# Threshold search on GpSimd: the order of two steps, and the engine that settles the ranks

## The chip, the core and the metric

The kernel runs on one core of a Trainium2 chip, as one program. The core has a matrix engine (TensorE, PE in the profile; its weight loads are PEld), a vector engine (VectorE, DVE), an engine for activation functions (ScalarE, ACT), a general engine (GpSimd, POOL) and an engine that issues transfers (SyncE, SP). Each works through a queue of its own in the order in which it was written; they meet through semaphores. The metric is the device time of one execution in microseconds, as the median of several runs.

## The reference

Two transformer layers over 2048 tokens of 128 features, with residual sums between them: windowed attention (16 heads), a mixture of 16 experts, a sparse attention (16 heads of 8 features, in which each row of scores keeps its 64 largest) and a second mixture of experts. The change touches the third part:

```python
attn = jnp.einsum('bhqd,bhkd->bhqk', q, k) / math.sqrt(DK)
dense = jnp.einsum('bhqk,bhkd->bhqd', jax.nn.softmax(attn, axis=-1), v)
_, idx = jax.lax.top_k(attn, TOPK)           # TOPK = 64 of T = 2048
...
attn_sp = jnp.where(keep, attn, jnp.float32(-1000000000.0))
sparse = jnp.einsum('bhqk,bhkd->bhqd', jax.nn.softmax(attn_sp, axis=-1), v)
gate = jax.nn.sigmoid(alpha_head)[None, :, None, None]
out = gate * dense + (1.0 - gate) * sparse
```

## The kernel before

The kernel doesn't sort. For every row of scores it looks for a threshold that lies between the 64th and the 65th largest of 2048 scores; a later stage applies it. `find_thresholds` does this for 16 heads x 16 tiles of 128 rows, so for 256 tiles, t = 16h + i. A tile goes through these stages:

- TensorE computes its scores into four PSUM banks (`fill_scores`, L1017: four matmuls of 512 columns), and VectorE copies them to a ring of four SBUF buffers `s` (`move`, L1118, the copy at L1122).
- ScalarE counts how many scores lie above a threshold, with a Sign activation and its sum over the row, three times: `count0` (L1071) with a first guess, `count1` (L1079) with the second threshold `b1`, `count2` (L1085) with the third, `nt0`; the last one writes the signs out as well.
- GpSimd computes the thresholds from the counts: `step1` (L1190, four instructions) makes `b1` from `count0`, `step2` (L1200, ten instructions) makes the third threshold from `count0` and `count1`. Each instruction of 128x1 elements waits for the one before it (the helper `do`, L1175), so all `tensor_tensor` stand at L1181 and nearly all `tensor_scalar` at L1184.
- TensorE computes the scores a second time into the other four banks, with everything above the third threshold pushed far down (`fill_near`, L1024: per bank a matmul over ones at L1030, one over the signs at L1034 and one of scores at L1013). The first kind waits until VectorE has read the bank for the tile before (`near_read`), the second until `count2` is done.
- VectorE takes the eight largest of each eighth of the row (`largest`, L1125, MAX8 at L1130) and from these 64 candidates the sixteen largest (`rank`, `drop`), with a bound on what the lists may have missed (`limit`, L1133).
- GpSimd settles groups of eight tiles (`settle`, L1216): from `count2` it takes which of the sixteen is the wanted rank, picks it and its neighbour, and writes the threshold `thr` and a flag (into `sd0`) for rows that need a full search. It does this in eight pieces, one per tile, behind `step1`.

After the search `rank_far_rows` (L1264) works on the flagged tiles in full; it begins with VectorE reading the flags.

The order on each engine is written out by hand. ScalarE, per turn: `count2` of tile i-3, `count1` of tile i-1, `count0` of tile i. GpSimd, per turn t: `step2` of tile t-1, `step1` of tile t, a settling piece. VectorE, per turn t: `limit` and first `rank` of tile t-4, the eight searches of tile t-3 with `drop` behind the third, the copy of tile t+1, second `rank`. TensorE: `fill_near` of tile i-3, then `fill_scores` of tile i+1. The counters on which they wait are `s_filled`, `s_moved`, `c0_done`, `t1_ready`, `c1_done`, `t2_ready`, `c2_done`, `near_filled`, `near_read`, `sorted_`, `bounded` and `settled`.

`KEPT` is the number of buffers for the groups' ranks; `limit` waits for a group's settling before its buffer is written again.

Of the kernel before, what the change touches and what calls it, by code (L numbers as in the profile page):

```python
# [945 lines left out]
def find_thresholds(nc, c, sem, parts, stacks, nt0, sd0, thr, mx_all, ps):  # L946
# [7 lines left out]
    RING, GROUP, KEPT, LISTS, DEPTH = 4, 8, 3, 8, 16  # L954
    PART = T // LISTS
    WANT = 2.0 * AIM - T
# [7 lines left out]
    with ExitStack() as ctx:  # L964
# [6 lines left out]
        def tb(name, shape, dt=F32):  # L971
            return search.enter_context(nc.sbuf_tensor(name, shape, dt))
# [15 lines left out]
        depth, sure = tb("f_depth", [P, GROUP]), tb("f_sure", [P, GROUP])  # L988
# [120 lines left out]
        def _(dve):  # L1109
# [23 lines left out]
            def limit(t):  # L1133
                g = t // GROUP
                if t % GROUP == 0 and g >= KEPT:
                    dve.wait_ge(settled, g - KEPT + 1)
                dve.wait_ge(near_read, LISTS * t + LISTS)
                dve.reduce_max(bound[g % KEPT][:, t % GROUP:t % GROUP + 1], cand[t % 2][:, 7::8], AX_X).then_inc(bounded, 1)
# [11 lines left out]

            move(0)
            for t in range(H1 * NT + 4):
                near, done = t - 3, t - 4
                if done >= 0:
                    limit(done)
                    rank(done, 0)
                for n in range(LISTS):
                    if 0 <= near < H1 * NT:
                        largest(near, n)
                    if n == 2 and done >= 0:  # L1160
                        drop(done)
                if t + 1 < H1 * NT:
                    move(t + 1)
                if done >= 0:
                    rank(done, 1)

        @block.gpsimd
        def _(pool):
# [17 lines left out]
            def total(t):  # L1186
                for n in (8, 4, 2, 1):
                    tt(t[:, :, 0:n], t[:, :, 0:n], t[:, :, n:2 * n], ALU.add)

            def step1(t):  # L1190
                i = t % NT
                if t:
                    pool.wait_ge(t2_ready, t)
                pool.wait_ge(c0_done, t + 1)
                two(u[:], c0[:, i:i + 1], T + 2.0 * AIM, 1.0, ALU.add, ALU.mult)
                tt(u[:], u[:], minus1[:], ALU.pow)
                two(gap[:, i:i + 1], u[:], -0.25 / AIM, sd0[:, t:t + 1], ALU.add, ALU.mult)
                pool.tensor_tensor(b1[:, i:i + 1], nt0[:, t:t + 1], gap[:, i:i + 1], ALU.add).then_inc(t1_ready, 1)  # L1198

            def step2(t):  # L1200

                i = t % NT
                pool.wait_ge(t1_ready, t + 1)
# [12 lines left out]
            def settle(g, n):  # L1216
                gs, e = slice(GROUP * g, GROUP * g + GROUP), top[g % KEPT]
                pool.wait_ge(t1_ready, min(GROUP * g + n + GROUP + 6, H1 * NT))
                if n == 0:
                    pool.wait_ge(sorted_, 3 * GROUP * (g + 1))  # L1220
                    pool.wait_ge(bounded, GROUP * (g + 1))
                    two(depth[:], c2[:, gs], -0.5, float(TOPK) - T / 2, ALU.mult, ALU.add)
                    tt(hot[:], ranks[:].unsqueeze(1).to_broadcast([P, GROUP, DEPTH]),
                       depth[:].unsqueeze(2).to_broadcast([P, GROUP, DEPTH]), ALU.subtract)
                elif n == 1:
                    tt(hot[:], hot[:], hot[:], ALU.mult)
                    two(hot[:], hot[:], 0.06, 1.0, ALU.is_lt, ALU.mult)
                elif n == 2:
                    tt(pick[:, :, 1:DEPTH], e[:, :, 0:DEPTH - 1], e[:, :, 1:DEPTH], ALU.add)
                    two(pick[:, :, 0], nt0[:, gs], -2.0, 0.0, ALU.mult, ALU.add)  # L1230
                    tt(pick[:], pick[:], hot[:], ALU.mult)
                elif n == 3:
                    total(pick)
                elif n == 4:
                    two(thr[:, gs], pick[:, :, 0], 0.5, 0.0, ALU.mult, ALU.add)
                    tt(pick[:], e[:], hot[:], ALU.mult)
                elif n == 5:
                    total(pick)
                elif n == 6:
                    total(hot)  # L1240
                else:
                    tt(sure[:], pick[:, :, 0], bound[g % KEPT][:], ALU.subtract)
                    two(sure[:], sure[:], 0.0, 1.0, ALU.is_ge, ALU.mult)
                    tt(sure[:], sure[:], hot[:, :, 0], ALU.mult)
                    two(sd0[:, gs], sure[:], -1.0, 1.0, ALU.mult, ALU.add)
                    pool.sem_inc(settled, 1)

            two(sd0[:], sd0[:], 4.0 * AIM * STEP, 0.0, ALU.mult, ALU.add)
            for t in range(H1 * NT + GROUP + 5):
                if t % NT == 0:  # L1250
                    pool.sem_clear(chain)
                    count[0] = 0
                if 1 <= t <= H1 * NT:
                    step2(t - 1)
                if t < H1 * NT:
                    step1(t)
                if t >= GROUP + 5:
                    settle((t - GROUP - 5) // GROUP, (t - GROUP - 5) % GROUP)
# [819 lines left out]
```

## Time and profile before

| | us |
|---|---|
| median of three runs | 5086.46 (5063.51 to 5087.27) |
| profiled execution | 5083.8 |
| span of its trace | 5082.1 |
| TensorE busy | 3843.8 (76%) |
| VectorE busy | 2872.7 (57%) |
| ScalarE busy | 2503.1 (49%) |
| GpSimd busy | 1408.2 (28%) |

The search takes the stretch from about 1565 to 3580 us. The profile's rows give a time from the span's start, a duration, the engine, the line of the kernel, the operation with what it writes and reads, and in brackets how long the engine stood idle before and what it waited for. An instruction of ScalarE with a row sum shows as two, the ACTIVATE and an ACTIVATION_READ_ACCUMULATOR that overlaps its end.

### The profile page before, as it was taken

What the parts mean: (1) busy time and instruction counts of PE and PEld (TensorE: products, weight loads), DVE (VectorE), ACT (ScalarE), POOL (GpSimd) and SP (SyncE); (2) the same over time, 40 slices, a digit from 0 to 9 for tenths busy, and PEclk for the clock granted to TensorE, in tenths of its full rate; (3) what the DMA queues carried; (4) which work ended last, traced back from release to release, by engine and by line L of the source; (5) the groups of instructions that cost most, each with busy time, mean ns of one, the idle gap of its engine ahead of it and who ended that gap; (6) DMA issues with size and microseconds to landing.
All of it is one profiled execution on the core that took longest, in us unless ns stands there. A gap on an engine that the chain in (4) does not pass through costs nothing. (4 is left out here: it accounts for less than half of the span.)

```text
span 5082.1 us, 60136 instructions
## 1 busy us (share of the span) xinstructions
PE 3843.8 (76%) x15994; PEld 1840.8 (36%) x16202; DVE 2872.7 (57%) x6694; ACT 2503.1 (49%) x3647; POOL 1408.2 (28%) x4500
## 2 busy tenths in 40 slices
PE   6999999899974666666666666666106999999978
PEld 4577777655541222222222222222002333333344
DVE  3221221244455777767777767776787666666635
ACT  1222222211125777777777777777004555555531
POOL 0000000000024666666666666666100000000000
PEclk7555555599976888888888888888558999999988
DMA  0000000000005300000000000000000000000000
GB/s 15 4 1 0 0 0 0 1 14 11 11 31 66 82 0 1 0 0 0 0 0 0 0 0 0 0 0 1 0 0 25 15 14 14 14 14 14 7 10 22
DMA packets 24342, 49.64 MB, mean 10 GB/s; under 512 B 6144, under 2 KB 13872, under 8 KB 24080
## 3 DMA queue, kind: packets, MB, share of 16 engines
q1 hardware_dynamic: 24208, 48.24, 4.1%
q14 instruction: 97, 0.79, 0.1%
q8 instruction: 37, 0.61, 0.0%
HBM read 34.20 MB, written 14.02 MB: 9 GB/s over the span
## 5 line engine op out<-in xcount | busy, mean ns | idle before, releaser
L1130 DVE MAX8 f_cand<-banks 128x8 f32<-128x256 f32 x2048 | 726.6, 416 | 594.9 <-PE banks L1013 568.6
L1617 DVE SCALAR_TENSOR_TENSOR b_em<-banks,b_e 128x512 f32<-128x512 f32 x1024 | 650.4, 683 | 332.9 <-ACT b_e L1557 202.7
L1034 PE MATMUL banks<-f_s,f_reject 128*128 128x512 bf16 x996 | 351.8, 486 | 639.1 <-ACT f_s L1085 637.2
L1557 ACT ACTIVATE b_e<-banks 128x512 f32<-128x512 f32 x1024 | 536.8, 605 | 451.9 <-PE banks L1471 352.6
L1079 ACT ACTIVATE f_unused<-f_s,f_b1s 128x2048 bf16<-128x2048 f32 x256 | 512.5, 2002 | 443.8 <-POOL f_b1s L1198 443.8
L1013 PE MATMUL banks<-f_k,f_q 128*128 (+1 forms) x2003 | 649.2, 479 | 61.8 <-DMA f_k<-parts_k 49.2
L1122 DVE TENSOR_SCALAR_CACHE_REDUCE f_s<-banks 128x2048 f32<-128x2048 f32 x256 | 581.9, 2273 | 35.8 <-PE banks L1013 35.8
L1071 ACT ACTIVATE f_unused<-f_s,nt 128x2048 bf16<-128x2048 f32 x256 | 508.4, 1986 | 50.6 <-DVE f_s L1122 50.6
L1085 ACT ACTIVATE f_s<-f_s,nt 128x2048 bf16<-128x2048 f32 x256 | 508.4, 1986 | 2.1 <-POOL nt L1214 2.1
L1494 PE MATMUL banks<-b_e,b_v 128*32 128x512 f32 x2048 | 490.6, 598 | 0.0
L1495 PE MATMUL banks<-b_em,b_v 128*32 128x512 f32 x2048 | 490.6, 598 | 0.0
L1030 PE MATMUL banks<-f_ones,f_reject 128*128 128x512 bf16 x1016 | 346.9, 391 | 92.1 <-DVE f_cand L1130 83.7
L1013 PEld LDWEIGHTS banks<-f_k,f_q 128*128 (+1 forms) x2048 | 246.0, 120 | 441.5 <-issue 299.0
L1034 PEld LDWEIGHTS banks<-f_s,f_reject 128*128 128x128 bf16 x1024 | 92.3, 111 | 815.2 <-ACT f_s L1085 721.4
L495 DVE COPY w_ptc<-banks 128x256 f32<-128x256 f32 x128 | 54.3, 425 | 551.1 <-PE banks L409 551.1
L1455 POOL COPY b_v<-v_all 128x128 f32 (+1 forms) x16 | 4.7, 296 | 1145.3 <-PE banks L1495 872.5
L1471 PE MATMUL banks<-b_q,b_kt 128*128 (+1 forms) x1021 | 305.2, 380 | 3.5
L1471 PE MATMUL banks<-b_q,b_km 128*128 (+1 forms) x900 | 280.5, 382 | 35.8 <-POOL b_v L1455 25.6
L372 POOL COPY w_q<-w_all_q 128x1024 f32 (+1 forms) x16 | 16.7, 1041 | 842.5 <-PE banks L419 652.8
L553 ACT COPY w_pto<-banks 64x256 f32<-64x256 f32 x128 | 46.7, 365 | 384.9 <-DVE w_ptc L495 384.9
L1030 PEld LDWEIGHTS banks<-f_ones,f_reject 128*128 128x128 bf16 x1024 | 105.0, 103 | 353.6 <-DVE f_cand L1130 307.0
L397 PE MATMUL banks<-w_k,w_q 64*128 64x192 f32 x512 | 210.6, 564 | 0.0
(344 smaller groups left out, 6268.5 us busy)
## 6 DMA issues: line engine op xcount, KB each, us to landing
f_q<-parts_q SPq DMA_DIRECT2D x36, 128.0 KB
f_k<-parts_k SPq DMA_DIRECT2D x36, 128.0 KB
stacks_q<-f_q SPq DMA_DIRECT2D x4, 1152.0 KB
stacks_k<-f_k SPq DMA_DIRECT2D x4, 1152.0 KB
b_km<-stacks_k SPq DMA_DIRECT2D x16, 288.0 KB
b_q<-stacks_q SPq DMA_DIRECT2D x16, 288.0 KB
b_kt<-stacks_k SPq DMA_DIRECT2D x16, 288.0 KB
e_gu<-in_w_gu SPq DMA_DIRECT2D x17, 184.0 KB, 2.2
```

What stands on the lines that cost most here:

```text
L1013: return pe.matmul(ps[:, bank + j], qs[:, ds(h, 1), i * P:(i + 1) * P].rearrange("p a q -> p (a q)"), ks[:, ds(h, 1), j * BLK:(j + 1) * BL ...
L1030: pe.matmul(ps[:, NB + j], reject[:], ones[:].to_broadcast([P, BLK]), start=True, stop=False, skip_group_check=True)
L1071: act.activation(unused[0][:], s[i % RING][:], ACT.Sign, bias=nt0[:, ds(t, 1)], accum_out=c0[:, i:i + 1]).then_inc(c0_done, 1)
L1079: act.activation(unused[1][:], s[i % RING][:], ACT.Sign, bias=b1[:, i:i + 1], accum_out=c1[:, i:i + 1]).then_inc(c1_done, 1)
L1085: act.activation(sign[i % RING], s[i % RING][:], ACT.Sign, bias=nt0[:, ds(t, 1)], accum_out=c2[:, ds(t, 1)]).then_inc(c2_done, 1)
L1122: dve.tensor_scalar(s[t % RING][:], ps[:, 0:NB].rearrange("p a k -> p (a k)"), 1.0, None, ALU.mult, ALU.max, accum_out=mx_all[:, t:t + 1]) ...
L1130: dve.max(cand[t % 2][:, 8 * n:8 * n + 8], ps[:, NB + n // 2, (n % 2) * PART:(n % 2 + 1) * PART]).then_inc(near_read, 1)
L1471: pe.matmul(ps[:, bank], keys[:, (j + c) * P:(j + c + 1) * P], r, start=True, stop=True).then_inc(signal, 1)
L1494: pe.matmul(ps[g:g + 32, 6], v9[b][:, n], e[n % KEPT][:], start=at_first, stop=at_last)
L1495: last = pe.matmul(ps[g + 32:g + 64, 6], v9[b][:, n], em[n % KEPT][:], start=at_first, stop=at_last)
L1557: act.activation(e[j % KEPT][:], ps[:, M_BANK[j % BATCH]], ACT.Exp).then_inc(exp_done, 1)
L1617: dve.scalar_tensor_tensor(out=em[j % KEPT][:], in0=ps[:, T_BANK[j % BATCH]], scalar=0.0, in1=e[j % KEPT][:], op0=ALU.is_ge, op1=ALU.mult) ...
```

## The change

GpSimd's loop now does `step1` of tile t ahead of `step2` of tile t-1: `step1` waits for the third threshold of tile t-2, and `step2` also waits for the second threshold of the next tile. Settling moves to VectorE: fourteen instructions per group of eight tiles, two per turn in seven of eight turns, behind the second and the sixth search of the turn, from the turn 12 after the group's first tile. The sums over the sixteen ranks become one reduction each instead of four halving sums; the pick of a rank becomes a comparison for equality; a row whose wanted rank is the first takes the mean of that rank and of the third threshold. `settled` now counts each instruction, there are two buffers for the ranks instead of three, and the loop on VectorE runs eight turns longer.

```diff
--- before.py
+++ after.py
@@ -951,8 +951,9 @@
 
 
 
-    RING, GROUP, KEPT, LISTS, DEPTH = 4, 8, 3, 8, 16
+    RING, GROUP, KEPT, LISTS, DEPTH = 4, 8, 2, 8, 16
     PART = T // LISTS
+    STEPS = 14
     WANT = 2.0 * AIM - T
     loads = [sem(f"f_load{g}") for g in range(4)]
     q_cleared, k_cleared, imaged = sem("f_qcleared"), sem("f_kcleared"), sem("f_imaged")
@@ -985,7 +986,7 @@
         c2 = tb("f_c2s", [P, H1 * NT])
         hot, pick = tb("f_hot", [P, GROUP, DEPTH]), tb("f_pick", [P, GROUP, DEPTH])
         minus1, u, over, den, inv, cross = (tb(f"f_{n}", [P, 1]) for n in ("minus1", "u", "over", "den", "inv", "cross"))
-        depth, sure = tb("f_depth", [P, GROUP]), tb("f_sure", [P, GROUP])
+        depth, sure, at, above, edge = (tb(f"f_{n}", [P, GROUP]) for n in ("depth", "sure", "at", "above", "edge"))
         block = search.enter_context(nc.Block())
 
         @block.sync
@@ -1133,7 +1134,7 @@
             def limit(t):
                 g = t // GROUP
                 if t % GROUP == 0 and g >= KEPT:
-                    dve.wait_ge(settled, g - KEPT + 1)
+                    dve.wait_ge(settled, STEPS * (g - KEPT + 1))
                 dve.wait_ge(near_read, LISTS * t + LISTS)
                 dve.reduce_max(bound[g % KEPT][:, t % GROUP:t % GROUP + 1], cand[t % 2][:, 7::8], AX_X).then_inc(bounded, 1)
 
@@ -1148,20 +1149,72 @@
                 dve.wait_ge(bounded, t + 1)
                 dve.match_replace(cand[t % 2][:], top[t // GROUP % KEPT][:, t % GROUP, 0:8], cand[t % 2][:], NEG).then_inc(sorted_, 1)
 
+            def settle(g, n):
+
+                gs, e, b = slice(GROUP * g, GROUP * g + GROUP), top[g % KEPT], STEPS * g
+                if n == 0:
+                    dve.wait_ge(settled, b)
+                    op = dve.tensor_scalar(depth[:], c2[:, gs], -0.5, float(TOPK) - T / 2, ALU.mult, ALU.add)
+                elif n == 1:
+                    dve.wait_ge(settled, b + 1)
+                    op = dve.tensor_tensor(hot[:], ranks[:].unsqueeze(1).to_broadcast([P, GROUP, DEPTH]),
+                                           depth[:].unsqueeze(2).to_broadcast([P, GROUP, DEPTH]), ALU.is_equal)
+                elif n == 2:
+                    dve.wait_ge(settled, b + 2)
+                    dve.wait_ge(sorted_, 3 * GROUP * (g + 1))
+                    op = dve.tensor_tensor(pick[:], e[:], hot[:], ALU.mult)
+                elif n == 3:
+                    op = dve.tensor_tensor(edge[:], hot[:, :, 0], nt0[:, gs], ALU.mult)
+                elif n == 4:
+                    dve.wait_ge(settled, b + 3)
+                    op = dve.reduce_sum(at[:], pick[:], AX_X)
+                elif n == 5:
+                    op = dve.reduce_sum(sure[:], hot[:], AX_X)
+                elif n == 6:
+                    dve.wait_ge(settled, b + 5)
+                    op = dve.tensor_tensor(pick[:, :, 1:DEPTH], e[:, :, 0:DEPTH - 1], hot[:, :, 1:DEPTH], ALU.mult)
+                elif n == 7:
+                    dve.wait_ge(bounded, GROUP * (g + 1))
+                    op = dve.tensor_tensor(depth[:], at[:], bound[g % KEPT][:], ALU.is_ge)
+                elif n == 8:
+                    dve.wait_ge(settled, b + 7)
+                    op = dve.reduce_sum(above[:], pick[:, :, 1:DEPTH], AX_X)
+                elif n == 9:
+                    dve.wait_ge(settled, b + 8)
+                    op = dve.tensor_tensor(sure[:], sure[:], depth[:], ALU.mult)
+                elif n == 10:
+                    dve.wait_ge(settled, b + 9)
+                    op = dve.tensor_tensor(above[:], above[:], edge[:], ALU.subtract)
+                elif n == 11:
+                    dve.wait_ge(settled, b + 10)
+                    op = dve.tensor_scalar(sd0[:, gs], sure[:], -1.0, 1.0, ALU.mult, ALU.add)
+                elif n == 12:
+                    dve.wait_ge(settled, b + 11)
+                    op = dve.tensor_tensor(above[:], above[:], at[:], ALU.add)
+                else:
+                    dve.wait_ge(settled, b + 13)
+                    op = dve.tensor_scalar(thr[:, gs], above[:], 0.5, None, ALU.mult)
+                op.then_inc(settled, 1)
+
             move(0)
-            for t in range(H1 * NT + 4):
+            for t in range(H1 * NT + GROUP + 4):
                 near, done = t - 3, t - 4
-                if done >= 0:
+                g, n = (t - GROUP - 4) // GROUP, 2 * ((t - GROUP - 4) % GROUP)
+                if 0 <= done < H1 * NT:
                     limit(done)
                     rank(done, 0)
-                for n in range(LISTS):
+                for j in range(LISTS):
                     if 0 <= near < H1 * NT:
-                        largest(near, n)
-                    if n == 2 and done >= 0:
+                        largest(near, j)
+                    if j == 1 and g >= 0 and n < STEPS:
+                        settle(g, n)
+                    if j == 2 and 0 <= done < H1 * NT:
                         drop(done)
+                    if j == 5 and g >= 0 and n < STEPS:
+                        settle(g, n + 1)
                 if t + 1 < H1 * NT:
                     move(t + 1)
-                if done >= 0:
+                if 0 <= done < H1 * NT:
                     rank(done, 1)
 
         @block.gpsimd
@@ -1183,14 +1236,10 @@
             def two(out, a, x, y, f, g):
                 do(pool.tensor_scalar(out, a, x, y, f, g))
 
-            def total(t):
-                for n in (8, 4, 2, 1):
-                    tt(t[:, :, 0:n], t[:, :, 0:n], t[:, :, n:2 * n], ALU.add)
-
             def step1(t):
                 i = t % NT
-                if t:
-                    pool.wait_ge(t2_ready, t)
+                if t >= 2:
+                    pool.wait_ge(t2_ready, t - 1)
                 pool.wait_ge(c0_done, t + 1)
                 two(u[:], c0[:, i:i + 1], T + 2.0 * AIM, 1.0, ALU.add, ALU.mult)
                 tt(u[:], u[:], minus1[:], ALU.pow)
@@ -1200,7 +1249,9 @@
             def step2(t):
 
                 i = t % NT
-                pool.wait_ge(t1_ready, t + 1)
+                pool.wait_ge(t1_ready, min(t + 2, H1 * NT))
+                if t:
+                    pool.wait_ge(t2_ready, t)
                 pool.wait_ge(c1_done, t + 1)
                 two(over[:], c1[:, i:i + 1], -WANT, 1.0, ALU.add, ALU.mult)
                 tt(den[:], c0[:, i:i + 1], c1[:, i:i + 1], ALU.subtract)
@@ -1213,49 +1264,15 @@
                 two(inv[:], sd0[:, t:t + 1], -SLOPE, cross[:], ALU.mult, ALU.add)
                 pool.tensor_scalar(nt0[:, t:t + 1], inv[:], over[:], b1[:, i:i + 1], ALU.mult, ALU.add).then_inc(t2_ready, 1)
 
-            def settle(g, n):
-                gs, e = slice(GROUP * g, GROUP * g + GROUP), top[g % KEPT]
-                pool.wait_ge(t1_ready, min(GROUP * g + n + GROUP + 6, H1 * NT))
-                if n == 0:
-                    pool.wait_ge(sorted_, 3 * GROUP * (g + 1))
-                    pool.wait_ge(bounded, GROUP * (g + 1))
-                    two(depth[:], c2[:, gs], -0.5, float(TOPK) - T / 2, ALU.mult, ALU.add)
-                    tt(hot[:], ranks[:].unsqueeze(1).to_broadcast([P, GROUP, DEPTH]),
-                       depth[:].unsqueeze(2).to_broadcast([P, GROUP, DEPTH]), ALU.subtract)
-                elif n == 1:
-                    tt(hot[:], hot[:], hot[:], ALU.mult)
-                    two(hot[:], hot[:], 0.06, 1.0, ALU.is_lt, ALU.mult)
-                elif n == 2:
-                    tt(pick[:, :, 1:DEPTH], e[:, :, 0:DEPTH - 1], e[:, :, 1:DEPTH], ALU.add)
-                    two(pick[:, :, 0], nt0[:, gs], -2.0, 0.0, ALU.mult, ALU.add)
-                    tt(pick[:], pick[:], hot[:], ALU.mult)
-                elif n == 3:
-                    total(pick)
-                elif n == 4:
-                    two(thr[:, gs], pick[:, :, 0], 0.5, 0.0, ALU.mult, ALU.add)
-                    tt(pick[:], e[:], hot[:], ALU.mult)
-                elif n == 5:
-                    total(pick)
-                elif n == 6:
-                    total(hot)
-                else:
-                    tt(sure[:], pick[:, :, 0], bound[g % KEPT][:], ALU.subtract)
-                    two(sure[:], sure[:], 0.0, 1.0, ALU.is_ge, ALU.mult)
-                    tt(sure[:], sure[:], hot[:, :, 0], ALU.mult)
-                    two(sd0[:, gs], sure[:], -1.0, 1.0, ALU.mult, ALU.add)
-                    pool.sem_inc(settled, 1)
-
             two(sd0[:], sd0[:], 4.0 * AIM * STEP, 0.0, ALU.mult, ALU.add)
-            for t in range(H1 * NT + GROUP + 5):
+            for t in range(H1 * NT + 1):
                 if t % NT == 0:
                     pool.sem_clear(chain)
                     count[0] = 0
-                if 1 <= t <= H1 * NT:
-                    step2(t - 1)
                 if t < H1 * NT:
                     step1(t)
-                if t >= GROUP + 5:
-                    settle((t - GROUP - 5) // GROUP, (t - GROUP - 5) % GROUP)
+                if t:
+                    step2(t - 1)
 
         search.close()
         rank_far_rows(nc, c, sem, qs, ks, sd0, thr, ps)
```

## Rows read from the trace of the kernel before

**Rows 1.** Windows view, 2200 to 2400 us: PE, PEld, DVE, ACT, POOL busy; clock.

```profile
2200.00:2400.00 200.00, 126.15 (x406) 44.35 (x412) 141.75 (x386) 155.86 (x155) 131.46 (x439) 0.85 0.00 0
```

**Rows 2.** List of waits, 2000 to 3200 us: total us, times, longest.

```profile
ACT f_unused L1079 <- POOL f_b1s L1198: 268.1, 155, 2.0
```

**Rows 3.** Timeline, first and last count 0: start us, us, engine, line, tiles.

```profile
1566.74 2.00 ACT L1071 ACTIVATE f_unused<-f_s,nt 128x2048 bf16<-128x2048 f32 x1 [50.61 <-DVE f_s L1122]
...
3551.16 1.98 ACT L1071 ACTIVATE f_unused<-f_s,nt 128x2048 bf16<-128x2048 f32 x1
```

**Rows 4.** Timeline of ScalarE and GpSimd over one tile.

```profile
2801.06 2.00 ACT L1079 ACTIVATE f_unused<-f_s,f_b1s 128x2048 bf16<-128x2048 f32 x1 [1.73 <-POOL f_b1s L1198]
...
2802.97 0.19 ACT L1079 ACTIVATION_READ_ACCUMULATOR f_unused<-f_s,f_b1s 128x1 f32 x1
2803.06 1.98 ACT L1071 ACTIVATE f_unused<-f_s,nt 128x2048 bf16<-128x2048 f32 x1
...
2803.34 0.19 POOL L1184 TENSOR_SCALAR f_over<-f_c1s 128x1 f32<-128x1 f32 x1 [1.07 <-ACT f_unused L1079]
...
2805.04 1.99 ACT L1085 ACTIVATE f_s<-f_s,nt 128x2048 bf16<-128x2048 f32 x1
...
2806.91 0.34 POOL L1214 TENSOR_SCALAR nt<-f_inv,f_over,f_b1s 128x1 f32<-128x1 f32 x1
...
2807.34 0.19 POOL L1184 TENSOR_SCALAR f_u<-f_c0s 128x1 f32<-128x1 f32 x1
...
2807.62 0.56 POOL L1181 TENSOR_TENSOR f_u<-f_u,f_minus 128x1 f32<-128x1 f32 x1
...
2808.63 0.19 POOL L1198 TENSOR_TENSOR f_b1s<-nt,f_gap 128x1 f32<-128x1 f32 x1
...
2808.94 2.00 ACT L1079 ACTIVATE f_unused<-f_s,f_b1s 128x2048 bf16<-128x2048 f32 x1 [1.82 <-POOL f_b1s L1198]
```

**Rows 5.** Timeline of ScalarE's count 2, TensorE and VectorE, two tiles.

```profile
2806.94 0.18 ACT L1085 ACTIVATION_READ_ACCUMULATOR f_s<-f_s,nt  x1
...
2807.18 1.89 PE L1034 MATMUL banks<-f_s,f_reject 128*128 128x512 bf16 x4 [3.04 <-ACT f_s L1085]
...
2809.60 1.09 DVE L1130 MAX8 f_cand<-banks 128x8 f32<-128x256 f32 x3 [3.38 <-PE banks L1013]
...
2814.82 0.19 ACT L1085 ACTIVATION_READ_ACCUMULATOR f_s<-f_s,nt  x1
...
2816.42 1.09 DVE L1130 MAX8 f_cand<-banks 128x8 f32<-128x256 f32 x3 [1.26 <-PE banks L1013]
...
2819.28 2.27 DVE L1122 TENSOR_SCALAR_CACHE_REDUCE f_s<-banks 128x2048 f32<-128x2048 f32 x1
```

**Rows 6.** Groups by line and shape, VectorE: busy us, mean ns.

```profile
L1130 DVE MAX8 f_cand<-banks 128x8 f32<-128x256 f32 x2048 | 726.6, 416 | 594.9 <-PE banks L1013 568.6 <-remote 26.2
...
L1818 DVE TENSOR_TENSOR g_ex<-g_masked,g_top 128x128 f32<-128x128 f32 x1 | 0.3, 284 | 0.0
...
L1822 DVE TENSOR_REDUCE g_low<-g_ex 128x16 f32<-128x128 f32 x1 | 0.3, 275 | 0.0
...
L158 DVE TENSOR_SCALAR n2var<-n2mvt 128x16 f32<-128x16 f32 x1 | 0.2, 175 | 0.0
```

**Rows 7.** Timeline of VectorE, then of GpSimd, ahead of the search.

```profile
1484.52 2.29 DVE L905 TENSOR_TENSOR i_qres<-i_q,i_qp 128x2048 f32<-128x2048 f32 x1
...
1489.69 6.03 DVE L908 TENSOR_TENSOR i_qres<-i_qres,i_qp 128x2048 f32<-128x2048 f32 x1
...
1488.66 4.92 POOL L937 TENSOR_TENSOR i_kres<-i_k,i_kp 128x2048 f32<-128x2048 f32 x1
1493.67 3.82 POOL L939 TENSOR_SCALAR i_kp<-i_kres 128x2048 bf16<-128x2048 f32 x1
```

**Rows 8.** Timeline of GpSimd's last settling.

```profile
3571.04 0.20 POOL L1184 TENSOR_SCALAR f_depth<-f_c2s 128x8 f32<-128x8 f32 x1 [2.02 <-DVE f_top L1144]
...
3580.01 0.20 POOL L1184 TENSOR_SCALAR sd<-f_sure 128x8 f32<-128x8 f32 x1
```

## The prediction

> **What bounds the kernel now.** I read the page's parts 1 and 2 first: TensorE leads over the whole span, but the slices of the threshold search look different. There no engine is full. The windows view of a quiet stretch of it [rows 1] gives, over 200 us or 25.7 tiles (the period follows), 4.91 us of TensorE per tile, 5.52 of VectorE, 6.07 of ScalarE and 5.12 of GpSimd. Something other than a busy engine sets the pace. The list of waits names it: ScalarE's second count waits for GpSimd's `b1` 155 times in 1200 us, 268.1 us together, 1.73 us per tile [rows 2]. The first of the 256 tiles' first counts starts at 1566.74, the last at 3551.16 [rows 3]: 1984.4 us over 255 intervals, 7.782 us a tile.
>
> The timeline shows the ring [rows 4]. Count 1 of a tile starts at 2801.06 and its sum is out at 2803.16 (2.10). GpSimd picks it up 0.18 later, and ten instructions of step 2 run until 2807.25 (3.91). After 0.09, step 1 of the next tile runs from 2807.34 to 2808.82 (1.48); 0.12 later count 1 of that tile starts. The sum is 7.88, this tile's whole period. Count 0's result, which step 1 needs, was ready at 2805.14 and lay there 2.2 us while GpSimd was in step 2. The settling pieces come behind step 1, in the stretch in which GpSimd would wait for count 1 anyway: they are free now.
>
> **Step 1 ahead of step 2.** Step 2 of tile t-1 now waits for `t1_ready` of tile t, so it stands behind count 0 of tile t; behind it in GpSimd's queue is step 1 of tile t+1, and count 2 of tile t-1 waits for it. Count 2 of t-1 comes on ScalarE only after count 0 of t+1, so that has room. What is late next, from rows 4:
> - ScalarE alone: 2.00 + 1.98 + 1.99 = 5.97 per tile; the three counts of the row follow each other without a gap.
> - GpSimd alone: 1.48 + 0.09 + 3.91 + 0.09 = 5.57.
> - Ring of one tile, count 0, step 1, count 1: 2.08 + 0.18 + 1.48 + 0.12 + 2.00 = 5.86.
> - Ring of two tiles, step 1, step 2, then count 2, count 1 and count 0 on ScalarE, then step 1: 5.48 + 0.12 + 5.97 + 0.10 + 0.18 = 11.85, or 5.93 per tile.
> All lie within 0.4 of each other, and ScalarE is the last by 0.04. With nothing else the period would be 5.97.
>
> **Settling on VectorE.** GpSimd loses work that cost nothing there. VectorE gains 14 instructions per eight tiles, two in each of seven tiles, between the searches for the lists' largest eight. Neighbours of the same shapes [rows 6]: three two-input operations over 128 elements at 0.284, three sums at 0.275, eight small ones at 0.175, 3.08 us in all, 0.38 per tile. That is the upper end for their own time. The lower one is 0.25, since VectorE's instructions overlap: three searches took 1.09 [rows 5], one lasts 0.416 [rows 6], so 0.34 lie from one start to the next, 0.075 less than each lasts; fourteen times that off leaves 2.03 us. I take 0.25, because the new operations too stand between searches. Their waits are for VectorE's own operation four searches earlier, or for ranks of two tiles before: met when asked. Behind them stand the searches, for whose reads TensorE waits before it refills those banks. One buffer fewer (KEPT 2) costs nothing: group g is settled by turn 8g+18, and group g+2 first writes at turn 8g+20.
>
> **The lock between VectorE and GpSimd.** No row has this pair together in the search, so I bound it by a pair just before it [rows 7]. A two-input VectorE operation of 2048 elements took 2.29 alone, and 6.03 when it started while a GpSimd operation ran: that one ended at 1493.58, and the other 2.14 later. The next GpSimd operation, begun at 1493.67, took 3.82 and ended 1.77 behind VectorE's end. The two exclude each other, one instruction at a time, and VectorE comes in at the next gap. In the search, then, a settling operation waits for the rest of one GpSimd instruction: between 0 and 0.56 (the longest, rows 4). Most are half as long, with 0.1 gaps; I take 0.12. The three sums read one tensor and I count no wait for them (no row has one beside GpSimd; at most the same price); the eleven others come to 0.17 per tile, and VectorE to 5.52 + 0.25 + 0.17 = 5.94 (5.77 to 6.67 with all upper ends). In return a GpSimd instruction is held for 0 to 0.284; I take 0.2, and 1.57 of them in a settling tile make 0.31. Put into the two-tile ring that is 12.16, or 6.08 per tile: the lock lifts the ring above ScalarE.
>
> The Trainium skill (GPSIMD Engine Reference, 1. Specifications) says that GpSimd shares its SBUF interface with VectorE and meets those VectorE instructions that have two SBUF inputs or run in a two-port mode. The trace agrees for two inputs; no run here shows a sum. By the page the sums stay free, as counted; were all fourteen caught instead, VectorE would be at 5.98 and the ring at 6.12, about 10 us more in all.
>
> **TensorE.** From the end of count 2's sum the first search starts 1.41 later in one tile (2815.01 to 2816.42) and 2.48 later in another (2807.12 to 2809.60), where four sign matmuls took 1.89 [rows 5]; the granted clock of 0.85 [rows 1] is a mix of stretches at 1.2 and 2.4 GHz. From first search to the end of the move is 5.13 (2816.42 to 2821.55), 0.1 more until seen, and with two settling operations 0.5 more: 5.7. Count 0 of the tile four further on would take that copy 7.88 after count 2's end. A 2.4 GHz tile delivers at 7.1, unseen; a 1.2 GHz one at 8.2, 0.3 late. Now 7.78 a tile hides it. If a quarter of the tiles begin so and part of it falls together with the ring's own waits, it is 0.02. So the period is 6.08 + 0.02 = 6.10, bounds 5.97 and 6.67.
>
> The Trainium skill (TensorE: Matmul & The Clock Gate, Part 1) has the half clock as the default that steady work lifts. With TensorE's pause before the sign matmuls shrinking (3.04 here, rows 5), that would take the 0.02 away, about 5 us; the rows show both levels and don't decide it.
>
> **The end.** The last group settles on GpSimd from 3571.04 to 3580.21, 9.2 us behind everything [rows 8]. Fourteen VectorE operations in a row, 3.08 and some 0.05 between, make 3.7: 5.5 saved. The way from the last count 0 to the last rank stays.
>
> **The sum.** 255 x (7.782 - 6.10) = 428.9, and 5.5: 434.4. The profiled execution took 5083.8 (span 5082.1), 2.7 below the median of 5086.46 and inside the runs' 5063.5 to 5087.3. 5083.8 - 434.4 = 4649.4, so **4650**. Each 0.1 us of period is 25.5 us.
>
> **Rivals.**
> - *Forecast*, period 5.97 to 6.25: 4616 to 4688. For it: four sums close together, and no engine pushed over its time. Chance 0.72.
> - *VectorE becomes the bound.* Each settling operation pays near the full 0.56 and overlaps nothing: 6.25 to 6.67, 4688 to 4795. For it: the lock is exclusive in rows 7, and GpSimd will be busy nine tenths of the time. Against: its instructions are mostly shorter. Chance 0.13.
> - *TensorE's clock.* If the stage ran at 1.2 GHz throughout, 16 matmuls at 0.43 (1.89 for four less a last one's tail) are 6.9 per tile: 4853; partly so, 4700 to 4850. Against: the level changes within the stage now, with less work. Chance 0.06.
> - *The ring isn't cut.* If step 1 is still held by step 2 (or count 0 by VectorE's copy), the period stays at 7.78 and only the end is gained: 5078, within 0.5%. Against: in rows 4 count 0's result lay ready for 2.2 us, so what held step 1 was its place in the queue. Chance 0.03.
> - *Slower.* GpSimd keeps the interface over its gaps, as one series, and a settling operation waits for the whole of a step. VectorE is then 5.52 + 0.38 + 11/8 of that wait, which passes 7.78 from 1.37 us on; with the 3.74 of rows 7, 11.0 a tile, 5910. Against: in rows 7 VectorE came in at a gap of 0.09. Chance 0.03.
> - Below 4616, by the other stages' spread alone (24 us between the runs): 0.03.
>
> **How the numbers follow.** The range of 4605 to 4730 takes the forecast, nearly all that lies below it and half of the second rival: 0.72 + 0.02 + 0.06, 8 in 10. About 0.5% can be told from no change here. Faster by more: 0.94; within: 0.03; slower by more: 0.03.
>
> **What would show it.** In the list of waits, ScalarE's 1.73 per tile before count 1 falls under 0.2. The first counts' starts stand 6.0 to 6.2 apart. GpSimd instructions (0.19 and 0.56 for the first two of step 1, rows 4) show longer ones beside VectorE's settling; the settling rows on VectorE last over 0.284 at times. The tail from last rank to far rows is some 4 us. I am wrong if ScalarE waits for VectorE's copy in most tiles (second rival), if the granted clock falls well under 0.85 (third), or if GpSimd's step 1 still follows step 2's end.

## The result and the profile after

The changed kernel took 4560.19 us in the median of four executions (4523.95 to 4606.87), the kernel before beside it 5082.82 (5063.51 to 5087.27); the ratio is 0.8955 with a 95% interval of 0.8879 to 0.903. The ratios are taken over executions within 1.5% of the fastest of their kernel, so they differ a little from those of the medians. The forecast was 4650 with a range of 4605 to 4730: right in direction, too small in size. In a second comparison it was 4600.19 against 5059.11, ratio 0.9111 (0.9041 to 0.9181). That the two intervals don't meet is a finding of its own and comes below.

The profiled execution took 4541.18 us, with a span of 4539.4. Its search first: the rows that answer [rows 3] and [rows 1]. The first is the row of count 0 in the view of one line (shortest, median and longest duration in ns, then the first and the last start), the second the windows view of 2100 to 2300 us (stretch and its length, then busy time of TensorE, its weight loads, VectorE, ScalarE and GpSimd with instruction counts, then the granted clock).

```profile
L1072 ACT ACTIVATE f_unused<-f_s,nt x256: 1984/1986/2003, 1495.0 to 3017.4; 128x2048 bf16<-128x2048 f32 x128
```

```profile
2100.00:2300.00 200.00, 150.03 (x525) 53.07 (x537) 189.31 (x557) 199.92 (x201) 141.03 (x471) 0.92 0.00 0
```

(3017.4 - 1495.0) / 255 = 5.970 us per tile, against 7.782 before. ScalarE is busy for 199.92 of 200 us: it has become the bound, with nothing left. VectorE is at 5.65 us per tile, GpSimd at 4.21, and the granted clock is 0.92. In the list of waits (total us, times, longest) between 1700 and 2900 us there remain, beside TensorE's:

```profile
POOL f_u L1237 <- ACT f_unused L1072: 104.6, 200, 0.7
DVE f_cand L1131 <- PE banks L1014: 62.5, 93, 1.3
```

The line of [rows 2] is gone: ScalarE waits for nobody. GpSimd now waits for count 0, by half a microsecond a tile (104.6 us in 200 waits).

One tile in the timeline, ScalarE and then GpSimd, answers [rows 4]:

```profile
2200.90 1.98 ACT L1086 ACTIVATE f_s<-f_s,nt 128x2048 bf16<-128x2048 f32 x1
...
2202.89 1.99 ACT L1080 ACTIVATE f_unused<-f_s,f_b1s 128x2048 bf16<-128x2048 f32 x1
...
2204.87 1.99 ACT L1072 ACTIVATE f_unused<-f_s,nt 128x2048 bf16<-128x2048 f32 x1
...
2206.86 1.99 ACT L1086 ACTIVATE f_s<-f_s,nt 128x2048 bf16<-128x2048 f32 x1
```

```profile
2201.16 0.19 POOL L1237 TENSOR_SCALAR f_u<-f_c0s 128x1 f32<-128x1 f32 x1 [0.53 <-ACT f_unused L1072]
...
2202.43 0.19 POOL L1247 TENSOR_TENSOR f_b1s<-nt,f_gap 128x1 f32<-128x1 f32 x1
2202.72 0.19 POOL L1237 TENSOR_SCALAR f_over<-f_c1s 128x1 f32<-128x1 f32 x1
...
2205.45 0.45 POOL L1237 TENSOR_SCALAR f_cross<-f_cross,f_inv 128x1 f32<-128x1 f32 x1
...
2206.37 0.34 POOL L1265 TENSOR_SCALAR nt<-f_inv,f_over,f_b1s 128x1 f32<-128x1 f32 x1
...
2205.46 0.27 DVE L1175 TENSOR_TENSOR f_pick<-f_top,f_hot 128x120 f32<-128x120 f32 x1
```

Step 1 starts at 2201.16 behind count 0 and is through at 2202.62; count 1, which needs it, starts at 2202.89. Step 2 follows at 2202.72, ends at 2206.71, and count 2, which needs it, starts at 2206.86. Both come 0.15 to 0.27 us ahead of need, 0.12 of which is the way to ScalarE. The rings of the prediction's list are there, and they are just short enough.

The end of the search on VectorE, which answers [rows 8]:

```profile
3037.27 0.23 DVE L1145 MAX8 f_top<-f_cand 128x8 f32<-128x64 f32 x1
3037.42 0.15 DVE L1157 TENSOR_SCALAR f_depth<-f_c2s 128x8 f32<-128x8 f32 x1
...
3039.67 0.17 DVE L1196 TENSOR_SCALAR thr<-f_above 128x8 f32<-128x8 f32 x1
3040.19 0.06 DVE L1332 MEMSET far_ones<- 128x1 f32 x1 [0.35 <-PEq L1277]
```

Fourteen operations from 3037.42 to 3039.84, 2.4 us in place of 9.2. From the start of the last count 0 to the start of the far rows' stage it is 22.8 us (3017.4 to 3040.2). It was 29.5, from 3551.2 [rows 3] to 3580.7, where the view of the stage's first line in the trace of before has it:

```profile
L1316 DVE TENSOR_SCALAR far_rows<-sd x1: 443/443/443, 3580.7 to 3580.7; 128x256 f32<-128x256 f32 x1
```

That is 6.7 saved.

**Where the time went.** 255 x (7.782 - 5.970) = 462.1, and 6.7: the search gives 468.8 us. The two spans differ by 542.7. The missing 74 us lie in code that the change doesn't touch, most of it in the windowed attention of the first layer. The windows view of that stage (same columns), before and after:

```profile
217.00:975.00 758.00, 758.00 (x2485) 547.04 (x2485) 160.17 (x441) 198.34 (x664) 31.34 (x59) 0.50 0.00 0
```

```profile
217.00:904.00 687.00, 686.30 (x2486) 497.18 (x2485) 160.09 (x441) 197.74 (x665) 30.99 (x58) 0.57 0.00 0
```

The same 2485 matmuls took 758 us at a mean clock of 0.50 and 687 at 0.57. In the second trace the clock stood at its upper level for a while, and two stretches of 40 us show what that is worth:

```profile
410.00:450.00 40.00, 40.00 (x132) 29.08 (x131) 9.10 (x25) 11.08 (x37) 2.17 (x4) 0.50 0.00 0
450.00:490.00 40.00, 39.65 (x234) 29.41 (x233) 16.06 (x44) 16.96 (x58) 4.33 (x8) 1.00 0.00 0
```

TensorE was busy for all of the 40 us before the clock rose. Such a stretch holds 132 matmuls at 0.50 and 234 at 1.00.

### The profile page after: what moved, and what is told of

The parts are those of the page before. It is cut to its first block and busy times, and to the rows that moved or that the text cites. A ratio compares the mean times of both kernels' runs of the same rounds, so it can differ in the third digit from the quotient of the medians.

```text
span 4539.4 us, 59741 instructions
## 1 busy us (share of the span) xinstructions
PE 3656.5 (81%) x15994; PEld 1748.9 (39%) x16202; DVE 2916.7 (64%) x7142; ACT 2477.6 (55%) x3647; POOL 1168.9 (26%) x3700
## 5 line engine op out<-in xcount | busy, mean ns | idle before, releaser
L1131 DVE MAX8 f_cand<-banks 128x8 f32<-128x256 f32 x2048 | 762.3, 420 | 92.1 <-PE banks L1014 90.0
L1014 PE MATMUL banks<-f_k,f_q 128*128 (+1 forms) x2003 | 555.4, 421 | 61.8 <-DMA f_k<-parts_k 49.2
L1031 PE MATMUL banks<-f_ones,f_reject 128*128 128x512 bf16 x1016 | 377.3, 388 | 212.4 <-DVE f_cand L1131 204.0
L1035 PE MATMUL banks<-f_s,f_reject 128*128 128x512 bf16 x996 | 300.9, 427 | 168.8 <-ACT f_s L1086 167.8
L1014 PEld LDWEIGHTS banks<-f_k,f_q 128*128 (+1 forms) x2048 | 220.5, 109 | 378.8 <-issue 192.7
L759 ACT ACTIVATE e_s<-banks 128x512 f32<-128x512 f32 x68 | 40.6, 597 | 337.4 <-PE banks L718 337.4
```

Source lines behind the costliest of these rows:

```text
L1014: return pe.matmul(ps[:, bank + j], qs[:, ds(h, 1), i * P:(i + 1) * P].rearrange("p a q -> p (a q)"), ks[:, ds(h, 1), j * BLK:(j + 1) * BL ...
L1031: pe.matmul(ps[:, NB + j], reject[:], ones[:].to_broadcast([P, BLK]), start=True, stop=False, skip_group_check=True)
L1131: dve.max(cand[t % 2][:, 8 * n:8 * n + 8], ps[:, NB + n // 2, (n % 2) * PART:(n % 2 + 1) * PART]).then_inc(near_read, 1)
```

## The experiments

### One half alone: the order of the steps

The kernel before, with only the order of the two steps changed:

```diff
 def step1(t):
-    if t:
-        pool.wait_ge(t2_ready, t)
+    if t >= 2:
+        pool.wait_ge(t2_ready, t - 1)
...
 def step2(t):
-    pool.wait_ge(t1_ready, t + 1)
+    pool.wait_ge(t1_ready, min(t + 2, H1 * NT))
+    if t:
+        pool.wait_ge(t2_ready, t)
...
-    if 1 <= t <= H1 * NT:
-        step2(t - 1)
     if t < H1 * NT:
         step1(t)
+    if 1 <= t <= H1 * NT:
+        step2(t - 1)
     if t >= GROUP + 5:
         settle((t - GROUP - 5) // GROUP, (t - GROUP - 5) % GROUP)
```

> The order of step 1 and step 2 alone is changed; settling stays on GpSimd. If GpSimd's own time decides (5.57 us for the two steps and 9.2/8 = 1.15 for a settling piece), the period is near 6.7 us and the execution about 200 us above the changed kernel's in the same stages. If the order alone was the gain, the period is 5.97 as in the changed kernel, and moving the settling was idle.

Measured: 4789.28 us (4784.95 to 4802.84) beside 5044.62 (4991.92 to 5093.65), ratio 0.9558 (0.949 to 0.9627). The row of count 0, a row of the waits, and GpSimd's timeline from the end of step 2 to the next step 1:

```profile
L1071 ACT ACTIVATE f_unused<-f_s,nt x256: 1984/1986/2002, 1576.4 to 3255.0; 128x2048 bf16<-128x2048 f32 x128
```

```profile
ACT f_unused L1079 <- POOL f_b1s L1198: 56.6, 112, 0.7
```

```profile
2005.14 0.34 POOL L1216 TENSOR_SCALAR nt<-f_inv,f_over,f_b1s 128x1 f32<-128x1 f32 x1
2005.57 0.20 POOL L1184 TENSOR_SCALAR thr<-f_pick 128x8 f32<-128x8 f32 x1
2005.85 0.46 POOL L1181 TENSOR_TENSOR f_pick<-f_top,f_hot 128x128 f32<-128x128 f32 x1
2006.40 0.19 POOL L1184 TENSOR_SCALAR f_u<-f_c0s 128x1 f32<-128x1 f32 x1
```

The period is (3255.0 - 1576.4) / 255 = 6.583, so the order alone brings 306 of the 462 us. GpSimd goes from step 2's end (2005.48) through two settling operations straight into step 1 (2006.40): it waits for no other engine there, and it is the bound; ScalarE waits for it 0.5 us a time (56.6 over 112). The expected 6.7 was a little high, and so were the 200 us over the changed kernel: 255 x (6.583 - 5.970) is 156. What was free before, because GpSimd waited at that place, costs 0.6 us a tile as soon as the wait is gone.

### The other half alone: settling on VectorE

The changed kernel with `step2(t - 1)` put ahead of `step1(t)` again, and their waits as before.

> Settling alone moves to VectorE; step 2 stays ahead of step 1. If the ring of count 1, step 2, step 1 sets the pace, the period stays 7.78 us and only the search's end gets some 6 us shorter. If the settling pieces on GpSimd were part of what held ScalarE, the period falls towards 6.6.

```profile
L1072 ACT ACTIVATE f_unused<-f_s,nt x256: 1984/1986/2002, 1518.9 to 3488.5; 128x2048 bf16<-128x2048 f32 x128
```

```profile
POOL f_over L1237 <- ACT f_unused L1080: 239.4, 104, 2.6
...
ACT f_unused L1080 <- POOL f_b1s L1247: 173.9, 104, 1.9
```

(3488.5 - 1518.9) / 255 = 7.724, and ScalarE's wait for `b1` stands at 173.9 us in 104 times, 1.67 each. Settling was not on the ring. The kernel before has 7.782 in its first trace and 7.750 in its second (below); so this half alone shows 0.03 to 0.06 us a tile, where two traces of the same code already lie 0.03 apart: a gain of its own can't be told from nothing. GpSimd, freed of it, just waits: 2.3 us a tile for count 1, where it was 1.07 in the tile of [rows 4]. The two halves give 306 us and at most 15 alone, and 462 together: settling is worth 156 us, but only behind the new order.

### How far the next limits are

The changed kernel with counts 0 and 1 over half the columns, and without the far rows' stage, so only the pace of the search is read:

```diff
-act.activation(unused[0][:], s[i % RING][:], ACT.Sign, ...
+act.activation(unused[0][:, 0:1024], s[i % RING][:, 0:1024], ACT.Sign, ...
-act.activation(unused[1][:], s[i % RING][:], ACT.Sign, ...
+act.activation(unused[1][:, 0:1024], s[i % RING][:, 0:1024], ACT.Sign, ...
...
-        rank_far_rows(nc, c, sem, qs, ks, sd0, thr, ps)
```

> The changed kernel with counts 0 and 1 over 1024 of the 2048 columns, and without the full search of far rows, so thresholds are off and only the search stage's pace is read. ScalarE then has some 4.1 us per tile. If the lock between VectorE and GpSimd costs what the prediction took, VectorE is next at 5.94 and GpSimd at 5.88. If it costs nothing, GpSimd stands at 5.57 and VectorE at 5.65 to 5.75. If it is still 5.97, ScalarE was not the bound.

```profile
L1072 ACT ACTIVATE f_unused<-f_s,nt x256: 1132/1148/1150, 1507.5 to 2934.8; 128x1024 bf16<-128x1024 f32 x128
```

```profile
2100.00:2300.00 200.00, 151.13 (x559) 50.90 (x568) 199.82 (x597) 159.74 (x215) 151.34 (x501) 0.99 0.00 0
```

```profile
ACT f_unused L1072 <- DVE f_s L1123: 120.0, 143, 1.4
ACT f_s L1086 <- POOL nt L1265: 40.6, 111, 0.5
```

(2934.8 - 1507.5) / 255 = 5.597. The period falls, so ScalarE was the bound; and VectorE is now busy 199.82 of 200 us, so it is full at 5.60 us a tile with all its settling. ScalarE waits for VectorE's copy, as it should then. GpSimd is hardly behind: its only wait in the list from 1700 to 2500 us, for count 0, adds up to 6.8 us, 0.05 a tile, which leaves it 5.55. The run doesn't separate the two. The prediction had put VectorE at 5.94. Without the lock's 0.17 it would have been 5.77, so the rest, too, was counted a little high; probably because the 5.52 of [rows 1] is busy time of tiles with a pause behind each, where the last operation overlaps with nothing. The changed kernel thus has 0.37 us a tile between its bound and the next two, some 95 us, for whoever takes work off ScalarE.

### The lock, as a difference

To that kernel, behind each settling operation, three more VectorE operations of 128x128; once with two inputs and once as sums with one:

```diff
                 op.then_inc(settled, 1)
+                if b + n:
+                    dve.wait_ge(extra, b + n)
+                for r in range(3):
+                    more = dve.tensor_tensor(x_out[r], x_in, x_b, ALU.mult)
+                more.then_inc(extra, 1)
```

and `more = dve.reduce_sum(x_out[r][:, :, 0], x_in, AX_X)` in the second.

> The kernel with shortened counts and, behind each of the two settling operations of a tile, three more two-input VectorE operations of 128x128: six per tile in seven of eight tiles. Each costs 0.20 us by itself, 1.05 per tile on the mean. If each also waits 0.12 for GpSimd, as the prediction took, the period is 1.7 above that of the kernel with shortened counts alone; if the lock costs VectorE nothing, 1.05 above.

> The same with three sums of 128x128 into 128x8 (one input) in place of the pairs. Both theories: about 1.05 above the kernel with shortened counts, since a sum reads one tensor. The difference between the pairs and the sums is the lock's price: 0.6 per tile if the prediction's size held, 0 if not.

The row of count 0 and the windows view of 1900 to 2100 us, for the pairs and then for the sums:

```profile
L1075 ACT ACTIVATE f_unused<-f_s,nt x256: 1133/1148/1151, 1580.4 to 3284.5; 128x1024 bf16<-128x1024 f32 x128
```

```profile
1900.00:2100.00 200.00, 135.62 (x467) 45.98 (x474) 197.68 (x651) 130.73 (x177) 145.68 (x416) 0.92 0.00 1
```

```profile
L1075 ACT ACTIVATE f_unused<-f_s,nt x256: 1132/1148/1150, 1577.2 to 3253.9; 128x1024 bf16<-128x1024 f32 x128
```

```profile
1900.00:2100.00 200.00, 137.20 (x472) 47.13 (x481) 199.04 (x662) 131.50 (x183) 126.37 (x422) 0.92 0.00 1
```

The pairs: (3284.5 - 1580.4) / 255 = 6.683, 1.086 above the shortened counts. The sums: (3253.9 - 1577.2) / 255 = 6.575, 0.978 above. There are 1344 extra operations, 5.25 a tile: 0.207 each for a pair, 0.186 for a sum, close to the 1.05 a tile expected without a lock. The difference, (1.086 - 0.978) / 5.25 = 0.02 us per operation, is a sixth of the wait that the prediction took, and even that is not seen as a wait. The view of the pairs' line (shortest, median and longest in ns):

```profile
L1206 DVE TENSOR_TENSOR f_unused<-f_unused x1344: 269/281/293, 1645.6 to 3322.4; 128x128 f32<-128x128 f32 x192
```

No pair of 1344 took longer than 0.293 us. About half of the 0.02 is a pair's own time (0.202 from start to start against 0.194 for a sum, next section); most of the rest is that VectorE stands idle 0.05 us a tile longer beside the pairs (197.68 against 199.04 of 200 us). GpSimd is the one that pays: its busy time is 4.87 us a tile beside the pairs (145.68 / 200 x 6.683) and 4.15 beside the sums, 0.14 per pair.

### The lock by itself

The changed kernel with a block ahead of all else, in which VectorE runs 20 operations at a time, with GpSimd idle or running operations of three sizes.

> The changed kernel with a block put in ahead: VectorE runs 20 two-input operations of 128x128 alone, beside GpSimd operations of 128x1, of 128x128, of 128x1024, and 20 sums beside 128x1024. If a GpSimd instruction locks VectorE out for its whole length: about 0.20 us each alone, 0.3 beside 128x1, 0.5 and more beside 128x128, some 2 us for those that meet a 128x1024 one. If the lock lasts only while operands stream: 0.20 to 0.22 beside 128x1, and waits only beside the long ones. Sums in both cases near 0.2, unless single inputs are locked out too.

The timeline, a window for each case:

```profile
12.29 4.13 DVE L153 TENSOR_TENSOR l_o<-l_a,l_b 128x128 f32<-128x128 f32 x20
...
16.56 4.13 DVE L153 TENSOR_TENSOR l_o<-l_a,l_b 128x128 f32<-128x128 f32 x20
16.75 7.83 POOL L169 TENSOR_SCALAR l_p<-l_p 128x1 f32<-128x1 f32 x24 [8.30 <-DVEq L149]
...
24.75 6.72 DVE L153 TENSOR_TENSOR l_o<-l_a,l_b 128x128 f32<-128x128 f32 x20 [4.07 <-POOLq L166]
24.85 9.67 POOL L172 TENSOR_TENSOR l_po<-l_pa,l_pb 128x128 f32<-128x128 f32 x16 [0.27 <-POOL l_p L169]
...
34.70 10.28 DVE L153 TENSOR_TENSOR l_o<-l_a,l_b 128x128 f32<-128x128 f32 x8 [3.22 <-POOLq L166]
34.79 10.04 POOL L172 TENSOR_TENSOR l_po<-l_pa,l_pb 128x1024 f32<-128x1024 f32 x4 [0.27 <-POOL l_po L172]
...
47.55 3.96 DVE L155 TENSOR_REDUCE l_r<-l_a 128x1 f32<-128x128 f32 x20
47.63 9.61 POOL L172 TENSOR_TENSOR l_po<-l_pa,l_pb 128x1024 f32<-128x1024 f32 x4 [2.79 <-DVEq L149]
```

The first of these GpSimd rows runs on after VectorE's twenty are through; its line by stretches, 16.5 to 20.7 us and then 20.75 to 24.6 (shortest, median and longest in ns):

```profile
L169 POOL TENSOR_SCALAR l_p<-l_p x10: 315/322/353, 16.8 to 20.4; 128x1 f32<-128x1 f32 x10
L169 POOL TENSOR_SCALAR l_p<-l_p x14: 191/192/193, 20.8 to 24.4; 128x1 f32<-128x1 f32 x14
```

Alone, twenty pairs took 4.13 us: at 0.28 for the last one, that is 0.20 from start to start. Beside a chain of 128x1 GpSimd operations they took 4.13 again: VectorE waits for nothing there. GpSimd does, by 0.13 an operation (0.322 against 0.192). Beside operations of 128x128 VectorE's twenty take 6.72, or 0.33 from start to start. Beside 128x1024 eight take 10.28, 1.28 each on the mean: every second one lasts about as long as GpSimd's operation, up to 2.43. The row ends with GpSimd's fourth operation; VectorE's other twelve follow alone, at 0.20. Twenty sums take 3.96 beside 128x1024, 0.194 from start to start, and none lasts longer than 0.287. So what VectorE waits goes with the size of GpSimd's operands, and beside one element per partition it is nothing, though such an instruction lasts 0.19 to 0.32 us here and up to 0.56 in the steps. All the steps' instructions have one element per partition. The Trainium skill (GPSIMD Engine Reference, 1. Specifications) names two-input VectorE instructions and those in a two-port mode as the ones that contend. The trace agrees: pairs wait beside the larger operands, sums (0.194 us) don't.

### The stage that the change doesn't touch

Both kernels again, unchanged.

> The changed kernel once more. If the windowed attention's 71 us less in its first trace belongs to the change, it is there again in every execution and the kernel before never shows it. If it is the granted clock of that stage, which differs between executions of the same code, the executions of both kernels spread by tens of us and the stage's length in the trace goes with its clock; the search stays at 5.97 per tile.

> The kernel before once more, for the windowed attention's length and granted clock: 755 us at 1.2 GHz as in its first trace if the stage belongs to the kernel, anything between that and some 680 if it differs between executions.

The kernel before took 4963.09 us this once, 100 under its first executions; the changed one 4537.03 to 4623.95 in six. The windows view of the windowed attention, before and then after, and the rows of count 0 in the same two traces:

```profile
202.00:866.00 664.00, 662.95 (x2496) 481.15 (x2495) 160.32 (x442) 198.85 (x669) 30.99 (x58) 0.60 0.00 0
```

```profile
217.00:883.00 666.00, 665.11 (x2485) 482.23 (x2485) 159.93 (x441) 198.14 (x665) 30.66 (x57) 0.59 0.00 0
```

```profile
L1071 ACT ACTIVATE f_unused<-f_s,nt x256: 1984/1986/2002, 1453.6 to 3429.9; 128x2048 bf16<-128x2048 f32 x128
```

```profile
L1072 ACT ACTIVATE f_unused<-f_s,nt x256: 1984/1987/2002, 1488.4 to 3010.8; 128x2048 bf16<-128x2048 f32 x128
```

The kernel before shows 664 us here at a clock of 0.60, where it had 758 at 0.50; the changed kernel 666 at 0.59, where it had 687 at 0.57. The stage's length goes with its clock and not with the kernel. The other experiments fall in line: from the first to the last use of one of the stage's tiles it is 762 us at 0.50 with the order alone, the pairs and the sums, as in the first trace of the kernel before, and 715 at 0.55 with settling alone and with the shortened counts. The search, in contrast, is 5.970 in both executions of the changed kernel and 7.782 and 7.750 in the two of the kernel before. Over all executions, 24 of the kernel before (4963.09 to 5093.65, mean 5047.7) and ten of the changed one (4523.95 to 4623.95, mean 4578.0), the difference is 469.6 us. The search alone gives 468.8 in the first pair of traces, and 8 less against the 7.750 of the second. Single executions spread by 36 to 39 us (one standard deviation), so the difference is good to some 14 us (one standard error) and the close match is luck. The first comparison's 523 is the search's gain and a draw of the clock; for the executions that left no trace the second part is argued from their spread and not shown stage by stage.

## Why the prediction was wrong

The forecast of 4649.4 lies 89.2 us above the measured median. The search gave 468.8 us where the sum had 434.4, which is 34.4 of them; the other 54.8 lie outside the search. With the search's gain as measured the sum would be 5083.8 - 468.8 = 4615, inside the range. What put the time outside it is therefore the sum's base, the other stages taken as fixed; the lock's terms are the step that failed within the search.

**Right: the bound, the ring and its cut.** The ring of count 1, step 2 and step 1 set the pace; cut, it gave way to ScalarE, and the sum's first end, 5.97, is the measured period to the third digit (5.970). The two halves behave as said: settling cost nothing on GpSimd before, and would cost there now. The slack of the two-tile ring, 0.04 a tile in the list, is seen as step 2's end just ahead of count 2. (ScalarE's 6.07 per tile, read from [rows 1], is 6.06; nothing rests on it.)

**Wrong: the lock's terms.** The prediction took one pair of long operations, which do exclude each other, and carried the price over by duration: 0.12 of waiting for VectorE per operation, 0.2 of holding for GpSimd in eleven of fourteen. VectorE's wait is nothing beside operands of one element per partition (4.13 us for twenty pairs, alone and beside them), and at most 0.02 in the kernel. GpSimd is held by 0.14 per pair of 128 elements, of which a group of eight tiles has three: the timeline above has one, GpSimd's operation at 2205.45 with 0.45 (its median over the run is 0.31), beside VectorE's pair at 2205.46 (of 120 elements). Of the other eleven operations the sums don't contend in the probe, and eight have eight elements per partition. On the mean nothing is left of it: the steps' fourteen instructions add up to 4.20 us a tile in the changed kernel's trace and to 4.22 in that of the kernel before. ScalarE doesn't wait for GpSimd in the list of waits, so the ring stayed under 5.97 (5.93 in the list of the prediction) and not at 6.08, and the term was 0.11 of the 0.13 us by which the period was too long; the other 0.02 was the matmuls at 1.2 GHz. At a clock of 0.92 such tiles are rarer, and ScalarE never waited for a copy. Together 255 x 0.13 = 33 us, and 1.2 at the end of the search (6.7 for 5.5).

**Wrong: the other stages as fixed.** The sum started from the profiled execution, 5083.8, and took 24 us, the spread of three executions, for everything outside the search, with a chance of 0.03 for a time below 4616 by it. That execution was among the longer ones: the windowed attention alone moves by 94 us (664 to 758) with its granted clock, and the whole kernel before by 130. A range with half of that below 4616 would have held the time. The trace of before had the sign: in that stage TensorE was busy for the whole 758 us and the granted clock was 0.50 throughout. At 132 matmuls per 40 us against 234 (rows above), some two fifths of the stage's time were at stake if the clock rose; that is an estimate from those two rows. What makes the clock rise in one execution and not in another stays open.

**The rivals.** VectorE as the bound, at 6.25 to 6.67, didn't come: it is full only at 5.60. TensorE's clock didn't fall, and step 1 no longer follows step 2's end. The slower case rested on a wait for a whole step, and VectorE waits for none.

**The two places on the Trainium skill.** By the first, the Trainium skill's GPSIMD Engine Reference, 1. Specifications, the sums stay free. The probe agrees (none over 0.287 us), and the sum had counted them so. The second, the Trainium skill's TensorE: Matmul & The Clock Gate, Part 1, has steady work lift the clock from its half. The search agrees: the granted clock went from 0.85 to 0.92 as TensorE's waits for count 2 fell from 385.2 us (2000 to 3200 us before) to 130.2 (1700 to 2900 us after), and the 0.02 taken for the clock was not needed. The windowed attention differs: TensorE was busy for 758 of 758 us there, at 0.50.

```profile
PE banks L1034 <- ACT f_s L1085: 385.2, 154, 3.5
```

```profile
PE banks L1035 <- ACT f_s L1086: 130.2, 179, 1.3
```

## What to carry to other kernels

Write down every ring that closes over two engines, with one tile and with two, beside each engine's own time; here that list gave the new period, 5.97, before the lock's terms were put on top, and the order of two steps in one queue was two thirds of the gain. Work that fills a wait is free only as long as the wait is there: a change that removes a wait has to take along what lived in it. A price of contention that was read from long operations doesn't carry over to short ones by their duration: put the two shapes side by side first. And a stage whose clock stands at its lower level while the engine is full belongs into the range, whatever the change touches.

## What the runs showed of the hardware

- What a two-input VectorE operation of 128x128 waits for GpSimd goes with the size of GpSimd's operands, not with how long its instruction lasts: from start to start it takes 0.20 us alone, 0.20 beside operations of 128x1, 0.33 beside 128x128 and 1.28 beside 128x1024. A sum of one input stays at 0.19 beside 128x1024. A GpSimd operation of 128x1 pays instead, with 0.32 us beside VectorE's pairs and 0.19 alone.
- VectorE operations of 128x128 without a wait on each other follow at 0.20 us though each lasts 0.28.
- A stage of full TensorE work ran at a granted clock of 0.50, 0.55, 0.57, 0.59 or 0.60 in different executions of the same code, and took 758 to 664 us with it. In one of them the clock rose to 1.00 after 40 us in which TensorE was busy throughout at 0.50, as it was for 758 us in another without a rise. What decides it is left open.
- ScalarE's Sign with a row sum takes 1.99 us for 2048 columns and 1.15 for 1024: half the columns save 0.84, not half.
